# Two layers of cross-attention: score matmuls of layer 0 on two row tiles, key tiles padded to 384

**Profiler page.** The page is one execution under the profiler, slowest core; times in us unless marked ns, Lnnn a source line. Parts: engine busy times, 40 slices in busy tenths (PEclk is TensorE's granted clock), DMA queues, the critical chain, the costliest instruction groups (busy, mean ns, idle before and its releaser), DMA issues.

```text
span 1582.1 us, 50835 instructions
## 1 busy us (share of the span) xinstructions
PE 1532.4 (97%) x20676; PEld 1110.2 (70%) x20676; DVE 1034.9 (65%) x2657; ACT 1118.6 (71%) x2501; POOL 936.9 (59%) x1035
## 2 busy tenths in 40 slices
PE   3799999999999999999999999999999999999998
PEld 2477667777667777667777667777767777767766
DVE  7676666666666666666666666666666666666642
ACT  3577767777767777767777767777776777776773
POOL 5266666655656655656655656655656655656542
PEclk9799999999999999999999999999999999999998
DMA  5432342332333332343332333333233333233211
GB/s 129 119 66 50 71 78 58 77 69 53 69 77 61 73 68 61 61 77 64 71 68 63 59 77 68 67 69 66 56 77 72 62 68 70 53 76 75 47 36 27
DMA packets 164742, 107.02 MB, mean 68 GB/s; under 512 B 80688, under 2 KB 163744, under 8 KB 164512
## 3 DMA queue, kind: packets, MB, share of 16 engines
q1 hardware_dynamic: 164512, 103.79, 32.3%
HBM read 21.32 MB, written 3.67 MB: 16 GB/s over the span
## 4 chain that ended last, share of the span: by engine, by line
PE 93%; DVE 3%; issue 1%; ACT 1%; DMA 1%; POOL 0%; POOLq 0%; ACTq 0%; DVEq 0%
PE proj L493 16%; PE proj L507 15%; PE ops L608 12%; PE proj L643 6%; PE sps L584 6%; PE sps L585 5%; PE ops L601 5%; PE sps L579 5%; PE proj L519 5%; PE mps L533 2%; PE mps L441 2%; PE mps L546 2%; PE proj L458 2%; PE proj L629 2%; PE mps L554 2%; PE ops L458 1%
## 5 line engine op out<-in xcount | busy, mean ns | idle before, releaser
L1332 POOL TENSOR_TENSOR KA<-k,KA 64x375 f16<-64x375 f32 x512 | 474.4, 927 | 347.1 <-ACT k L850 319.5
L907 ACT ACTIVATE prob<-sps 128x448 f32<-128x448 f32 (+1 forms) x768 | 396.5, 539 | 136.3 <-PE sps L585 73.1
L1117 DVE TENSOR_REDUCE mx<-mps 112x1 f32<-112x375 f32 x640 | 323.2, 542 | 195.7 <-PE mps L546 128.4
L849 ACT ACTIVATE KA<-proj 64x375 f16<-64x375 f32 x512 | 243.8, 476 | 159.5 <-PE proj L493 156.4
L584 PE MATMUL sps<-qA,KA 128*128 128x112 f16 (+1 forms) x1536 | 203.1, 217 | 2.8 <-DMA qB<-mT 2.0
L585 PE MATMUL sps<-qB,KB 65*128 65x112 f16 (+1 forms) x1536 | 202.0, 216 | 0.0
L608 PE MATMUL ops<-V,prob 128*64 128x65 f32 (+3 forms) x6144 | 201.5, 222 | 0.0
L608 PEld LDWEIGHTS ops<-V,prob 128*64 128x64 f32 (+3 forms) x6144 | 188.1, 131 | 12.9 <-issue 6.3
L1117 DVE TENSOR_REDUCE mx<-sps 112x1 f32<-112x375 f32 x384 | 190.4, 537 | 0.0
L584 PEld LDWEIGHTS sps<-qA,KA 128*128 128x128 f16 (+1 forms) x1536 | 160.7, 111 | 33.8 <-issue 8.1
L493 PE MATMUL proj<-ctxh,wh 128*128 128x375 f16 x512 | 167.1, 326 | 0.5 <-ACT k L850 0.5
(11 more groups left out here) (134 smaller groups left out, 3161.7 us busy)
## 6 DMA issues: line engine op xcount, KB each, us to landing
KB<-KA SPq DMA_DIRECT2D x64, 375.0 KB, 6.2
qA<-qh SPq DMA_DIRECT2D x128, 112.0 KB, 2.5
ctx<-in_ctxT SPq DMA_DIRECT2D x32, 375.0 KB, 5.6
K<-kh SPq DMA_DIRECT2D x64, 187.5 KB, 4.9
q<-qh SPq DMA_DIRECT2D x64, 112.0 KB, 2.9
KR<-kh SPq DMA_DIRECT2D x128, 46.9 KB, 2.0
K<-kl SPq DMA_DIRECT2D x32, 187.5 KB, 4.9
x<-in_x SPq DMA_DIRECT2D x32, 112.0 KB, 2.2
```

Of the source, the lines that this page charges most:

```text
L849: nc.scalar.activation(KA[r, 2 * t + half, :], bank[r, 0:S], ACT.Copy)
L907: nc.scalar.activation(prob[0:rows, u % NPROB, :], sps[0:rows, u % 2, 0:G], ACT.Exp, scale=SCALE1 if layer else SCALE0).then_inc(exp_done[ ...
L1117: nc.vector.tensor_reduce(mx[layer][0:T, at:at + 1], bank, AX.X, ALU.max).then_inc(max_done[layer], 1)
L1332: nc.gpsimd.tensor_tensor(out, a, hi, ALU.subtract).then_inc(done, 1)
```

**Old kernel.**

- time, median of 3 runs: 1579.4 us (1579.34 to 1583.06)
- profiled execution, its own time: 1583.86 us
- its span in the profile: 1582.1 us
- PE busy (matmul): 1532.4 us, 97%
- PEld busy (weight load): 1110.2 us, 70%
- ScalarE (ACT) busy: 1118.6 us, 71%
- VectorE (DVE) busy: 1034.9 us, 65%
- GpSimd (POOL) busy: 936.9 us, 59%
- chain that ended last: PE 93%, VectorE 3%, others 1% or less each

**Reference program.**

```python
# x (32, 112, 256), context (32, 375, 256); 16 heads in both layers
# layer 0: bit_quant rounds a weight to -1, 0, 1 times its mean size; head size 16
xn = layer_norm(x, ln_gamma, ln_beta)
q = xn @ bit_quant(Wq).T + bq
k = context @ bit_quant(Wk).T + bk
v = context @ bit_quant(Wv).T + bv
probs = softmax(einsum('bqhd,bkhd->bhqk', q, k) * 16 ** -0.5)
x = x + (einsum('bhqk,bkhd->bqhd', probs, v) @ bit_quant(Wo).T + bo)
# layer 1: head size 64
normed = x * rsqrt(mean(square(x)) + 1e-6) * norm_w
q, k, v = normed @ wq, context @ wk, context @ wv
attn = softmax(einsum('bhqd,bhkd->bhqk', q, k))
out = x + einsum('bhqk,bhkd->bhqd', attn, v) @ wo
```

**Modification.** All key tiles get 384 columns a head (`SPAD`), so that the third chunk has 128 keys as well; the padding is filled once. `KB` and `qB` are filled to 128 rows by a DMA from a small tile `plain`, and layer 1 contracts all 128. In layer 0 a head's contraction has 49 rows (the row for the maximum, then three blocks of 16) and a head pair lies on partitions 0 to 48 and 64 to 112; the matmul of one head has 112 columns instead of 224 for two, and a call of `scores0` alternates between the two row tiles and between the two `sps` banks, so that it makes two units. The output columns of `ops`, the bias, the output weights and the order of the maxima follow the new order of heads (left out below). Row scores of heads 8 to 11 of layer 1 are made by `rows1` in four banks instead of by `row1` in two. The order of work on TensorE, ScalarE, VectorE and GpSimd is rearranged around it.

```diff
     CH = [(c * P, min(P, S - c * P)) for c in range(3)]
+    SPAD = 3 * P
+    ROWS0 = 1 + 3 * 16
     TOKENS = ((0, 64), (64, T - 64))
...
         k32 = [sb("k32_0", [P, 2, S], F32), sb("k32_1", [P, 4, S], F32)]
-        K0 = sb("K0", [P, 8, S], F16)
-        q0 = sb("q0", [P, 8, 2, T], F16)
-        KR = sb("KR", [P, KT, S], F16)
+        K0 = sb("K0", [P, 8, SPAD], F16)
+        q0 = sb("q0", [P, 8, T], F16)
+        KR = sb("KR", [P, KT, SPAD], F16)
         QR = sb("QR", [P, KT, 2, T], F16)
-        kh0 = sb("kh0", [P, KT, S], F16)
-        kl0 = sb("kl0", [P, KT, S], F16)
-        KA = sb("KA", [P, H, S], F16)
-        KB = sb("KB", [P, H, S], F16)
+        kh0 = sb("kh0", [P, KT, SPAD], F16)
+        kl0 = sb("kl0", [P, KT, SPAD], F16)
+        KA = sb("KA", [P, H, SPAD], F16)
+        KB = sb("KB", [P, H, SPAD], F16)
         qA = sb("qA", [P, H, T], F16)
...
             return mps[0:T, i, 0:S] if i < 2 else sps[0:T, i - 2, 0:S]
+
+        def chunk(layer, u):
+
+            return u % 3 if layer else u // 2 % 3
...
                 sp.wait_ge(k_lo[0], n * 2 + 2)
-                for rows, half in ((0, kh0), (32, kl0), (64, kh0)):
-                    sp.dma_start(K0[rows:rows + 32, :, :], half[:]).then_inc(k0_in, 16)
+                for block, half in enumerate((kh0, kl0, kh0)):
+                    for h in (0, 64):
+                        at = h + 1 + 16 * block
+                        sp.dma_start(K0[at:at + 16, :, :], half[h:h + 64, :, :]).then_inc(k0_in, 16)
...
                 sp.wait_ge(ql0_ready, n * 2 + 2)
-                for rows, half in ((0, qh0), (32, qh0), (64, ql0)):
-                    sp.dma_start(q0[rows:rows + 32, :, :, :], half[:]).then_inc(q0_in, 16)
+                for block, half in enumerate((qh0, qh0, ql0)):
+                    for h in range(2):
+                        at = 64 * h + 1 + 16 * block
+                        sp.dma_start(q0[at:at + 16, :, :], half[64 * h:64 * h + 64, :, h, :]).then_inc(q0_in, 16)
...
                 sp.wait_ge(max0_read, n + 1)
-                sp.dma_start(q0[96:97, :, :, :].rearrange("o u h n -> o (u h) n"), mT[0][0:H, :]).then_inc(mrow_in[0], 16)
+                for h in range(2):
+                    sp.dma_start(q0[64 * h:64 * h + 1, :, :], mT[0][8 * h:8 * h + 8, :]).then_inc(mrow_in[0], 16)
...
                     load(m + 1)
+                if b is None:
+                    rest = slice(65, P)
+                    sp.dma_start(KB[rest, :, :], plain[rest, :].unsqueeze(1).to_broadcast([P - 65, H, SPAD])
+                                 ).then_inc(kb_fill, 16)
+                    sp.dma_start(KB[64:65, :, :], plain[0:1, :].unsqueeze(1).to_broadcast([1, H, SPAD])
+                                 ).then_inc(kb_fill, 16)
+                    sp.dma_start(qB[rest, :, :], plain[rest, 0:T].unsqueeze(1).to_broadcast([P - 65, H, T])
+                                 ).then_inc(kb_fill, 16)
                 if n is not None:
...
                         r = slice(32 * q, 32 * q + 32)
-                        pe.matmul(row_bank(q), QR[r, t, head, :], KR[r, t, :], start=True, stop=True,
+                        pe.matmul(row_bank(q), QR[r, t, head, :], KR[r, t, 0:S], start=True, stop=True,
                                   tile_position=(32 * q, 0)).then_inc(max_full[0], 1)
...
-                pe.wait_ge(qh1_ready, b * 2 + 1 + heads[0] // 8)
-                taken(pe, f"K1.{heads[-1] // 2}", b)
-                if heads[0] > 0:
-                    pe.wait_ge(max_done[1], b * H + heads[0])
+                pe.wait_ge(qh1_ready, b * 2 + 1 + min(heads) // 8)
+                taken(pe, f"K1.{max(heads) // 2}", b)
+                if min(heads) > 0:
+                    pe.wait_ge(max_done[1], b * H + min(heads))
                 elif b < LAST:
...
                     r = slice(64 * (h % 2), 64 * (h % 2) + 64)
-                    pe.matmul(row_bank(h % 4 if h < QUADS else h % 2), qh1[r, h // 8, h % 8 // 2, :], KA[r, h, :],
+                    pe.matmul(row_bank(h % 4 if h < QUADS else h % 2), qh1[r, h // 8, h % 8 // 2, :], KA[r, h, 0:S],
                               start=True, stop=True, tile_position=(64 * (h % 2), 0)).then_inc(max_full[1], 1)
-
-            def row1(h, b):
-
-                pe.wait_ge(qA1_in, b * 64 + 64)
-                pe.wait_ge(k_lo[1], b * H + h + 1)
-                pe.wait_ge(max_done[1], b * H + (h - 3 if h < QUADS + 2 else h - 1))
-                pe.matmul(row_bank(h % 2), qA[:, h, :], KA[:, h, :], start=True, stop=True).then_inc(max_full[1], 1)
...
-            def scores(layer, u, b, after0=False):
-
-                g, c = u // 3, u % 3
-                at, rows = CH[c]
+            def scores0(pair, b):
+
+                g, c = divmod(pair, 3)
+                keys = slice(P * c, P * c + P)
+                if pair >= 1:
+                    pe.wait_ge(exp_done[0], b * 12 + 2 * pair)
+                for i in range(4):
+                    for h in range(2):
+                        r = slice(64 * h, 64 * h + ROWS0)
+                        mm = pe.matmul(sps[:, h, T * i:T * i + T], K0[r, 4 * g + i, keys], q0[r, 4 * g + i, :],
+                                       start=True, stop=True, tile_position=(64 * h, 0))
+                        if i == 3:
+                            mm.then_inc(s_full[0], 1)
+
+            def scores1(u, b, after0=False):
+
+                g, c = divmod(u, 3)
+                keys = slice(P * c, P * c + P)
                 if u >= 2:
-                    pe.wait_ge(exp_done[layer], b * 12 + u - 1)
-                elif layer == 1 and after0:
+                    pe.wait_ge(exp_done[1], b * 12 + u - 1)
+                elif after0:
                     pe.wait_ge(exp_done[0], b * 12 + 12 + 11 + u)
-                if layer == 0:
-                    for i in range(2):
-                        mm = pe.matmul(sps[0:rows, u % 2, 2 * T * i:2 * T * i + 2 * T], K0[0:97, 2 * g + i, at:at + rows],
-                                       q0[0:97, 2 * g + i, :, :], start=True, stop=True)
-                else:
-                    for i, h in enumerate(heads1(g)):
-                        o = sps[0:rows, u % 2, T * i:T * i + T]
-                        pe.matmul(o, KA[:, h, at:at + rows], qA[:, h, :], start=True, stop=False)
-                        mm = pe.matmul(o, KB[0:65, h, at:at + rows], qB[0:65, h, :], start=False, stop=True)
-                mm.then_inc(s_full[layer], 1)
+                for i, h in enumerate(heads1(g)):
+                    o = sps[:, u % 2, T * i:T * i + T]
+                    pe.matmul(o, KA[:, h, keys], qA[:, h, :], start=True, stop=False)
+                    mm = pe.matmul(o, KB[:, h, keys], qB[:, h, :], start=False, stop=True)
+                mm.then_inc(s_full[1], 1)
...
-                g, c = u // 3, u % 3
+                g, c = u // 3, chunk(layer, u)
                 rows = CH[c][1]
...
                 if layer == 0:
+                    half, h = u // 6, u % 2
                     for j in range(4):
-                        mm = pe.matmul(ops[32 * j:32 * j + 32, g // 2, T * (g % 2):T * (g % 2) + T],
-                                       V0[0:rows, c, 4 * g + j, :], p[:, T * j:T * j + T],
-                                       start=c == 0, stop=c == 2, tile_position=(0, 32 * j))
+                        mm = pe.matmul(ops[32 * j:32 * j + 32, half, T * h:T * h + T],
+                                       V0[0:rows, c, 8 * half + 2 * j + h, :], p[:, T * j:T * j + T],
+                                       start=c == 0 and h == 0, stop=c == 2, tile_position=(0, 32 * j),
+                                       skip_group_check=True)
                 else:
...
-                def v1(u, k):
-                    if b is not None:
-                        value_tile1(u, b, 1 - parity, (k,))
-
-                v1(3, 0)
+                def v1(first, end):
+                    for u in (3, 4, 5):
+                        steps = [n for n in range(6) if first <= 6 * (u - 3) + n < end]
+                        if b is not None and steps:
+                            value_tile1(u, b, 1 - parity, steps)
+
+                v1(0, 3)
                 late_rows1(12, b)
+                v1(3, 5)
+                s0(1)
+                v1(5, 10)
                 s0(2)
-                v1(3, 1)
-                s0(3)
-                v1(4, 0)
-                s0(4)
                 late_rows1(14, b)
                 w0(0)
-                s0(5)
-                s0(6)
-                v1(4, 1)
+                s0(3)
+                v1(10, 13)
                 if b is not None:
                     transpose_max1(b)
-                s0(7)
                 if m is not None:
                     transpose_x(0, m)
-                s0(8)
-                v1(5, 0)
-                s0(9)
+                s0(4)
+                v1(13, 14)
                 w0(4)
-                s0(10)
-                s0(11)
-                v1(5, 1)
+                s0(5)
```

(116 more changed lines are left out.)

**Effect.** Change in run time: +0.87%.

The kernel after takes 1594.88 us (median of 4, 1594.2 to 1595.35) against 1581.01 us before on the same chip, a ratio of 1.0087 with a 95% interval of 1.0069 to 1.0104. Its profiled execution took 1595.35 us.

The account below looks back on a forecast made before the run. TensorE was taken to bound the kernel: 0.7, 0.2 and 0.2 us saved make 1.1 us a turn, less 0.25 for lost ping-pong; 0.85 us times 31 turns is 26 us, giving 1553 us (1535 to 1570 in 8 of 10 cases).

Parts of the forecast that it names:

- TensorE's own row of work: Whole kernel: TensorE, 93% of the chain, bounds it; shortening its work shortens the turn as long as ScalarE keeps up.
- Layer 0's scores on two row tiles: Layer 0 scores: 24 matmuls of 224 columns become 24 pairs of 112; 2.34 us a batch becomes 1.64, 0.7 saved.
- the 0.7: Overlap factor from row scores: four matmuls of 375 columns take 0.45 us on 64-row tiles, 0.64 on full rows.
- Row scores in pairs: Layer 1 row scores: four full row scores turn into two pairs, 0.2 us a batch saved.
- The padding: Layer 1 scores: padded chunk brings 32 matmuls a batch from 220 to 213 ns, another 0.2 us saved.
- The hand-over of both banks: Layer 0 scores: a pair fills both score banks, so TensorE waits for both exponentials; 0.25 us a batch taken back.
- The other side: Layer 0: row tiles hardly overlap, six hand-overs stall about 0.25 us each; 1.1 us a turn lost, 1613 us; slower 0.08.

Follow-up runs that it names:

- the kernels where xn is early: Kernel after with row scores of heads 14 and 15 issued earlier, alone (1566.2 us) or with the square as tensor_scalar too (1567.61 us).

**Why the prediction was wrong.**

The forecast was 1553 us (1535 to 1570), from 1.1 us a turn saved on TensorE and 0.25 us given back; measured were 1594.88 us against 1581.01. A turn handles one batch and took 47.27 us before and 47.96 after, by the distance from one normalised x (`xn`) to the next.

- **The cause of the slowdown.** The forecast took TensorE's own row of work as the path and asked only whether ScalarE keeps up. It passed over the third path: row scores of heads 14 and 15, their maxima on VectorE, the square of the normalising factor, xn, the transpose of x on TensorE. In the kernel before this path had nothing to spare: the transpose started 0.15 us behind xn's end, and TensorE already waited 0.25 us a turn for it (0.34 us from the start of the matmul ahead, and 0.10 in the kernels where xn is early), although the chain that ended last was 93% TensorE. After the change the square of 112x1 numbers on VectorE starts 0.03 us behind a GpSimd tensor_tensor of 1.03 us and takes 1.01 us instead of 0.15, xn meets the next one, and the transpose comes one GpSimd instruction later: 41.3 us of TensorE's waits in 31 turns. With that one square written as tensor_scalar the kernel took 1561.55 us, 1.11 us a turn less. With the square left as it was and only an addition of GpSimd moved, it took 1571.31 us; the same move made the kernel before slower, 1590.37 us. The Trainium skill, SBUF — State Buffer, "Who interferes with whom", has the rule: a VectorE instruction with two SBUF inputs and a GpSimd one that reads SBUF exclude each other, and the later one "**fully blocks**". The trace agrees: 1.01 us, ending 0.01 us behind the GpSimd instruction, against 0.20 us for the form with one tensor and a scalar.
- **Layer 0's scores on two row tiles: 0.7 us a turn saved; this term failed too.** Counted as the forecast did, from the first start of a group to the next work, eight matmuls take 0.30 us where four took 0.39, which would be 0.54 us in six pairs (a factor of 0.77 at 112 columns; the 0.7 came from matmuls of 375). But the count leaves out what lies ahead of the group. The last projection before a pair takes 0.31 us to the next start, each of 69 times in 23 turns, and 0.22 before the full-height score matmuls of the kernel before. So a pair between two projections takes as long as the four matmuls that it replaced, and three of the six pairs follow a projection. The row scores on 64 rows, from which the factor was taken, have the same 0.09 us ahead of them.
- **Row scores in pairs: 0.2 us, measured 0.15** (19.72 to 19.57 us for the part of the turn that holds them). Four matmuls of 0.64 us became 0.46 and the 0.09 ahead of them, and a wait of 0.15 us between them went; the first layer 0 pair, which lies in this part of the turn up to its start, adds its 0.09.
- **The padding: 0.2 us, too small.** In the kernel before, padded alone, it was 0.37 us. The forecast counted the 32 matmuls of the short chunk from their durations, which overlap, and nothing for going from 65 rows to 128. The distance of starts fell from 0.0517 us to 0.0493 for the full chunks too, and from 0.0546 for the short one.
- **The hand-over of both banks: 0.25 us a turn back, too small.** It was right that it would take back part. In the kernel with the square as tensor_scalar the layer 0 stage, from its first score matmul to the first of layer 1, takes 9.89 us against 9.63, and 0.39 of it is the query projection that moved in. That is 0.13 us net of the 0.54, so 0.41 lost. Waits for ScalarE's exponentials are 0.17 of it; most of the rest lies in the passages between full-height and tiled matmuls, as above. A unit of layer 1 scores behind the stage waits another 0.22 for exponentials, so these waits together are 0.39.
- **The sum.** 0.13 us saved in the layer 0 stage, 0.15 with the row scores and 0.37 by the padding, less 0.22: 0.43 us a turn, which is what the kernel with the square as tensor_scalar shows (47.27 to 46.85), against 0.85 forecast. With 1.11 lost to the chain on VectorE the turn is 0.68 us slower, as measured (47.96). In the two traces the 30 turns from the first to the last are together 18.6 us longer, the start and the last turns 2.1 and 5.0 us shorter: 11.5. The medians are 13.9 us apart, as the execution traced before lies 2.9 us above its median and the one after 0.5.
- **The other side.** Slower had a chance of 0.08, with row tiles that hardly overlap and hand-overs that cost 1.5 us. Neither happened: the tiles overlap within a group, and the waits for exponentials are 0.39 us. The kernel with the square changed (1561.55 us) is 20.7 us faster than the kernel before, measured beside it (1582.21), not far from the 26 forecast, but that is in part luck: of the 22.4 us between the two traces the 30 turns give 13.8, and the start and the last turns, which the forecast put at nothing, the rest.

**What to carry to other kernels.**

When a change shortens the engine that bounds a kernel, list every chain that rejoins it and its slack, not only the busiest other engine; where an instruction starts at the same short distance behind another engine's in every turn, that engine is on the path, whatever share the chain that ended last gives it. Count the cost of a group of tiled matmuls from the start of the work before it to the start of the work behind it. Look for VectorE instructions that take several times their usual duration and lay GpSimd's timeline beside them; on a path that matters, give an operation on a single column the form with a scalar operand, and take durations of VectorE from a trace only with the note of what GpSimd did then. A tuned order of work is also tuned in phase: the same shift of 0.8 us on GpSimd was worth -0.82 us a turn in one kernel and +0.29 in the other.

**What the runs showed of the hardware.**

- A tensor_tensor of 112x1 took from 0.15 to 1.01 us by when it started within a GpSimd instruction; a tensor_scalar of 112x1 took 0.20 to 0.21 us beside the same instruction, and one of 112x256 in float32 took 0.41, 0.71 or 1.00 us. Beside fills by GpSimd, VectorE's tensor_scalar of 128x512 took 5.49 us instead of 0.49, and one of 128x2 took 4.42 instead of 0.17. At which size the hold begins, no run measured.
- The wait comes in steps of GpSimd's instructions, 1.1 us here, so a small shift of either side can move a chain by a whole step or by nothing.
- Score matmuls of 112 columns start every 0.0493 us when all have 128 rows and 128 weight columns, every 0.0517 when every second one has 65 rows, and every 0.0546 when the weights have 119 columns besides.
- A full-height matmul takes 0.09 to 0.10 us longer to the next start when a group on row tiles follows: 0.31 instead of 0.22 us with 512 columns, 0.25 instead of 0.16 with 375, 0.21 instead of 0.11 with 256.
